# Graph attention in groups of one 128-edge tile: maxima by a segmented scan, weights per edge, denominator from a column of ones

## The diff under test

A group is now one tile, so that a block is padded to 128 edges and not to 512: 880 tiles. Eight tiles are worked on together. The maximum is taken over 128 columns for each tile; a scan over the eight maxima of a group with a reset (`restart`) where the block changes gives the running maxima, and a table made in `load_records` holds a1 for each tile and destination lane. TensorE brings a1 and the maximum back to the edges (`each`: the turned one-hot as weights and two columns), so that VectorE and ScalarE form one weight per edge and not one for each lane and edge. ScalarE makes the weighted one-hot of a tile (`aim`), and TensorE multiplies it with the gathered rows without a transpose. The table has a column of ones, so that the denominator is column 257 of the product. VectorE adds to the accumulator once per tile. The code is cut here; the functions that it replaces stand above.

```diff
-CUT_A = cut(4, 8)
+CUT_A = cut(1, 40)
+GT8 = 8
+RING = 5
+BODY = 10
...
+def gather_quads(pool, table, rows, records, s_pass, s_rows, s_out):
+    ring = RING * 2
+    for q in range(CUT_A.NT // 4):
+        s = q % ring
+        if q >= ring:
+            pool.wait_ge(s_out, (q - ring + 1) * 4)
+            pool.sem_inc(s_pass, 1)
+        for j in range(4):
+            pool.indirect_dma_start(
+                out=rows[:, s * 4 + j, :], out_offset=None, in_=table,
+                in_offset=bass.IndirectOffsetOnAxis(ap=records[:, q * 4 + j, 0:1], axis=0)).then_inc(s_rows[s], 16)
...
         @block.tensor
+            def spread(i, n, h):
+                g = i * BODY + n
+                b, s = n % RING, n % RING * 2 + h
+                wait(pe, s_hotT, g * 2 + (h - 1))
+                pe.wait_ge(s_miss, g + 1)
+                pe.wait_ge(s_rows[s], (i * (BODY // RING) + (n // RING + 1)) * 64)
+                for j in range(4):
+                    k = h * 4 + j
+                    nc.tensor.matmul(ps_a[h][:, j, :], miss[b][:, :, k], low[:], start=True, stop=False)
+                    a2 = rows[:, s * 4 + j, D + 1:D + 2].to_broadcast([P, P])
+                    ins = nc.tensor.matmul(ps_a[h][:, j, :], a2, m.ident[:], start=False, stop=True)
+                ins.then_inc(s_bc, 1)
+            def weigh(i, n, h):
+                s = n % RING * 2 + h
+                for j in range(4):
+                    t = (i * BODY + n) * GT8 + (h * 4 + j)
+                    pe.wait_ge(s_hot_w, t + 1)
+                    wait(pe, s_acc, t - 3)
+                    nc.tensor.matmul(ps_o[j][:], hot_w[j][:], rows[:, s * 4 + j, 0:D + 1], start=True, stop=True)\
+                        .then_inc(s_out, 1)
+            def each(i, n):
+                g = i * BODY + n
+                pe.wait_ge(s_hotT, g * 2 + 2)
+                pe.wait_ge(s_negm, g + 1)
+                wait(pe, s_arg, g)
+                for j in range(GT8):
+                    ins = nc.tensor.matmul(ps_e[:, j, :], hotT[j // 4][:, j % 4 * P:(j % 4 + 1) * P],
+                                           both[:, :, bass.ds(g * GT8 + (j + 1), 1)], start=True, stop=True)
+                ins.then_inc(s_each, 1)
             def body(i, first):
+                for n in range(BODY):
+                    before = (i, n - 1) if n else (i - 1, BODY - 1)
+                    for h in range(2):
+                        spread(i, n, h)
+                        if not (first and n == 0):
+                            weigh(*before, h)
+                    each(i, n)
...
+        @block.scalar
+            def aim(i, n, h):
+                g = i * BODY + n
+                act.wait_ge(s_minus, g + 1)
+                for j in range(4):
+                    k = h * 4 + j
+                    t = g * GT8 + k
+                    wait(act, s_out, t - 3)
+                    nc.scalar.activation(hot_w[j][:], miss[n % RING][:, :, k], ACT.Identity, scale=minus[n % 2][:, k:k + 1],
+                                         bias=weight[n % 2][:, k:k + 1]).then_inc(s_hot_w, 1)
+            def keep(i, n, h):
+                g = i * BODY + n
+                act.wait_ge(s_max, g * 2 + (h + 1))
+                wait(act, s_each, g)
+                nc.scalar.activation(hotT[h][:], ps_a[h][:].rearrange("p j e -> p (j e)"), ACT.Copy, scale=-1.0 / LOW, bias=1.0)\
+                    .then_inc(s_hotT, 1)
+            def exponents(i, n):
...
+                nc.scalar.activation(scale[b][:], dm[b][:], ACT.Exp).then_inc(s_scale, 1)
...
+                nc.scalar.activation(weight[b][:], arg[b][:], ACT.Exp).then_inc(s_weight, 1)
...
+                nc.scalar.activation(minus[b][:], weight[b][:], ACT.Copy, scale=-1.0).then_inc(s_minus, 1)
...
         @block.vector
+            def mark(i, n):
...
+                v.tensor_tensor(miss[n % RING][:], lanes[:], keys, ALU.not_equal).then_inc(s_miss, 1)
+            def highest(i, n, h):
+                g = i * BODY + n
+                dve.wait_ge(s_bc, g * 2 + (h + 1))
+                v.tensor_reduce(cmax[n % 2][:, h * 4:(h + 1) * 4], ps_a[h][:], AX.X, ALU.max).then_inc(s_max, 1)
+            def shift(i, n):
...
+                dve.wait_ge(s_max, g * 2 + 2)
+                ch.link(v.tensor_tensor_scan(top[b][:], m.restart[:, at], cmax[b][:], top[1 - b][:, GT8 - 1:GT8], ALU.add, ALU.max))
+                ch.link(v.scalar_tensor_tensor(tn[:], top[b][:], -1.0, both[:, 0, bass.ds(g * GT8 + 1, GT8)], ALU.mult, ALU.add))
+                v.scalar_tensor_tensor(negm, tn[:], SLOPE, tn[:], ALU.mult, ALU.min).then_inc(s_negm, 1)
...
+                ch.link(v.tensor_tensor(dm[b][:], negm, earlier, ALU.subtract))
+                v.tensor_scalar_min(dm[b][:], dm[b][:], 0.0).then_inc(s_dm, 1)
+            def exponent(i, n):
...
+                dve.wait_ge(s_each, g + 1)
+                ch.link(v.tensor_tensor(z[:], rows[:, s:s + GT8, D + 1], ps_e[:, :, 0], ALU.subtract))
+                ch.link(v.scalar_tensor_tensor(lk[:], z[:], SLOPE, z[:], ALU.mult, ALU.max))
+                wait(dve, s_weight, g - 1)
+                ch.link(v.tensor_tensor(arg[b][:], lk[:], ps_e[:, :, 1], ALU.add))
+                ch.link(v.tensor_scalar_min(arg[b][:], arg[b][:], 0.0))
+                dve.sem_inc(s_arg, 1)
+            def add(i, n, h):
+                dve.wait_ge(s_scale, i * BODY + (n + 1))
+                for j in range(4):
+                    k = h * 4 + j
+                    t = (i * BODY + n) * GT8 + k
+                    b = dve.value_load(m.etab_a[0:1, bass.ds(t, 1)], min_val=0, max_val=NB - 1)
+                    dve.wait_ge(s_out, t + 1)
+                    wait(dve, s_acc, t)
+                    acc = m.acc_all[:, bass.ds(b * AW, D + 1)]
+                    v.scalar_tensor_tensor(acc, acc, scale[n % 2][:, k:k + 1], ps_o[j][:], ALU.mult, ALU.add).then_inc(s_acc, 1)
             def body(i, first):
+                for n in range(BODY):
+                    before = (i, n - 1) if n else (i - 1, BODY - 1)
+                    highest(i, n, 0)
+                    if not (first and n == 0):
+                        add(*before, 0)
+                    highest(i, n, 1)
+                    shift(i, n)
+                    if not (first and n == 0):
+                        add(*before, 1)
+                    exponent(i, n)
+                    mark(*((i, n + 2) if n + 2 < BODY else (i + 1, n + 2 - BODY)))
...
 def prepare(nc, m, a):
+            ch.link(v.memset(tab[:, :, D:D + 1], 1.0))
...
 def load_records(nc, m):
+                nc.tensor.transpose(ps_turned[0:TL, :], m.a1n[:], m.ident[:]).then_inc(s_turned, 1)
...
+                    ins = nc.tensor.matmul(ps_table[:, part], m.ones_f[0:1, :], row[0:1, part], start=True, stop=True)
...
+                    ins = nc.tensor.matmul(ps_a1[:, part], turned[0:TL, :], of_block[0:TL, part], start=True, stop=True)
...
+                line.step(v.tensor_copy(turned[0:TL, :], ps_turned[0:TL, :]))
+                line.step(v.memset(m.both[:], 0.0))
+                line.step(v.memset(m.restart[:], 0.0))
+                dve.wait_ge(s_table, 1)
+                line.link(v.tensor_copy(table[:], ps_table[:, 0:NT]))
+                v.tensor_scalar(of_block[:], table[:], m.lane[:], None, ALU.is_equal).then_inc(s_row, 1)
+                line.link(v.tensor_tensor(m.restart[:, 1:NT], table[:, 1:NT], table[:, 0:NT - 1], ALU.not_equal))
+                line.step(v.tensor_scalar(m.restart[:, 1:NT], m.restart[:, 1:NT], LOW, None, ALU.mult))
+                dve.wait_ge(s_a1, 1)
+                line.step(v.tensor_copy(m.both[:, 0, 1:NT + 1], ps_a1[:, 0:NT]))
```

More of the change, by code:

```diff
@@ L69 @@
 ROW = 264
-LOW = -1.0e30
-FLOOR = 1.0e20
+LOW = -(2.0 ** 100)
+AW = 264
+GT8 = 8
+RING = 5
+BODY = 10
 SLOPE = 0.01
@@ L528, in attention @@
         cx = Ctx(nc, stack, "att", Arena(m.big, m.free, BIG))
[L529 to L546, removed]
@@ L547, in attention @@
-        ps_a2 = [cx.pb(f"ps_a2{p}", [P, K]) for p in range(2)]
-        ps_t = cx.pb("ps_t", [P, K])
-        ps_o = [cx.pb(f"ps_o{p}", [P, D]) for p in range(2)]
+        NT, GROUPS = CUT_A.NT, CUT_A.NT // GT8
+        rows = cx.sb("rows", [P, RING * GT8, ROW])
+        key = cx.sb("key", [P, NT + 2 * GT8], BF16)
+        lanes = cx.sb("lanes", [P, P, GT8], BF16)
+        miss = [cx.sb(f"miss{b}", [P, P, GT8], BF16) for b in range(RING)]
+        low = cx.sb("low", [P, P], BF16)
+        hotT = [cx.sb(f"hotT{b}", [P, 4 * P]) for b in range(2)]
@@ new lines, in attention @@
+        hot_w = [cx.sb(f"hot_w{b}", [P, P]) for b in range(4)]
+        cmax = [cx.sb(f"cmax{b}", [P, GT8]) for b in range(2)]
+        top = [cx.sb(f"top{b}", [P, GT8]) for b in range(2)]
+        tn = cx.sb("tn", [P, GT8])
+        dm = [cx.sb(f"dm{b}", [P, GT8]) for b in range(2)]
+        scale = [cx.sb(f"scale{b}", [P, GT8]) for b in range(2)]
+        z = cx.sb("z", [P, GT8])
+        lk = cx.sb("lk", [P, GT8])
+        arg = [cx.sb(f"arg{b}", [P, GT8]) for b in range(2)]
```

(173 more changed lines are left out.)

1 line of the change is left out of this document (added).

## What the kernel has to compute

```python
h = features @ W_layer.T + b_layer
a1 = (h @ w_a1.T + b_a1)[:, 0]
a2 = (h @ w_a2.T + b_a2)[:, 0]
v = jax.nn.leaky_relu(a1[row] + a2[col], negative_slope=LEAKY_SLOPE)
m = jax.ops.segment_max(v, row, num_segments=n)
ev = jnp.exp(v - m[row])
s = jax.ops.segment_sum(ev, row, num_segments=n)
att = ev / s[row]
out = jax.ops.segment_sum(att[:, None] * h[col], row, num_segments=n)
```

## Where the time went without the edit

| | |
|---|---|
| median of 3 runs | 6735.09 us (6734.65 to 6740.29) |
| profiled execution | 6739.8 us, span 6738.1 us |
| TensorE (PE) busy | 4895.4 us, 73% |
| VectorE (DVE) busy | 3367.3 us, 50% |
| ScalarE (ACT) busy | 1501.9 us, 22% |
| GpSimd (POOL) busy | 4343.6 us, 64% |
| first gather of the attention | 843.4 us after the start of the span |

### Its profile

How to read it: one execution, slowest core, us unless ns; L and a number is a source line. 1 busy time by engine, 2 the same in 40 slices (tenths; PEclk the granted TensorE clock), 3 DMA queues, 4 the chain that set the end, 5 groups by cost and what they waited for, 6 DMA issues and landing times. The chain is left out here.

```text
span 6738.1 us, 108063 instructions
## 1 busy us (share of the span) xinstructions
PE 4895.4 (73%) x22434; PEld 3348.4 (50%) x22435; DVE 3367.3 (50%) x10508; ACT 1501.9 (22%) x3455; POOL 4343.6 (64%) x4476
## 2 busy tenths in 40 slices
PE   5678877777776409999516888887788787833992
PEld 3453266666665409999413333333433333323992
DVE  7687666666665811111025555554555555463115
ACT  0005634444443105555200000000000000001551
POOL 5777477777776567777765777777377777702003
PEclk7759989999998559999756566666765666555996
DMA  4100044444446331111033333334333333442113
GB/s 147 36 1 1 7 104 105 107 106 105 107 106 89 115 112 37 37 37 37 19 107 108 105 105 104 104 105 101 99 105 104 105 105 105 102 128 78 36 36 123
DMA packets 312125, 569.27 MB, mean 84 GB/s; under 512 B 102616, under 2 KB 207410, under 8 KB 310592
## 3 DMA queue, kind: packets, MB, share of 16 engines
q0 software_dynamic: 192496, 409.66, 24.0%
q1 hardware_dynamic: 96048, 136.12, 5.9%
q10 hardware_dynamic: 23328, 21.24, 0.9%
HBM read 469.64 MB, written 97.06 MB: 84 GB/s over the span
## 5 line engine op out<-in xcount | busy, mean ns | idle before, releaser
L518 POOL DMA_INDIRECT all_big<-table,all_big x2784 | 2677.2, 962 | 1043.6 <-issue 846.2
L746 PE MATMUL conv_ps_o<-all_big 128*128 128x256 f32 x3520 | 1802.6, 624 | 444.4 <-DMA all_big<-table,all_big 206.4
L746 PEld LDWEIGHTS conv_ps_o<-all_big 128*128 128x128 f32 x3520 | 808.3, 282 | 1438.1 <-DVE all_big L757 1132.9
L766 DVE TENSOR_TENSOR all_big<-all_big,conv_ps_o 128x256 f32 x1760 | 741.4, 421 | 1095.8 <-PE conv_ps_o L746 992.2
L192 POOL DMA_INDIRECT list_b<-first_place_b x831 | 802.4, 966 | 303.3 <-issue 261.0
L192 POOL DMA_INDIRECT list_a<-all_big x545 | 554.2, 1017 | 216.5 <-issue 171.1
L588 PE MATMUL att_ps_o<-all_big 128*128 128x256 f32 x2048 | 534.2, 408 | 42.6 <-DVE all_denom L642 41.2
L757 DVE TENSOR_SCALAR all_big<-all_lane_row,all_big 128x128 f32<-128x128 f32 x1760 | 526.4, 299 | 14.3 <-issue 14.2
L1188 POOL DMA_INDIRECT all_big<-results,all_out_gather x150 | 161.3, 1076 | 523.6 <-PEq L1885 437.7
L588 PEld LDWEIGHTS att_ps_o<-all_big 128*128 128x128 f32 x2048 | 403.3, 208 | 98.3 <-DVE all_denom L642 45.0
L602 PE MATMUL att_ps_a<-all_ident_h,all_big 128*128 128x128 bf16 x1024 | 232.4, 227 | 264.4 <-DMA all_big<-table,all_big 234.3
(11 more groups left out here) (301 smaller groups left out, 6429.8 us busy)
## 6 DMA issues: line engine op xcount, KB each, us to landing
all_big<-table,all_big POOLq DMA_INDIRECT x2784, 2.7
slots<-pre_zeros SPq DMA_DIRECT2D x1, 13568.0 KB
ea_x<-slots SPq DMA_DIRECT2D x106, 128.0 KB
results<-ea_y ACTq DMA_DIRECT2D x106, 128.0 KB
list_b<-first_place_b POOLq DMA_INDIRECT x831, 3.2
table<-all_big SPq DMA_DIRECT2D x50, 256.0 KB
list_a<-all_big POOLq DMA_INDIRECT x545
all_big<-in_e0w SPq DMA_DIRECT2D x1, 8192.0 KB
```

The costliest lines, as they stand in the source:

```text
L518: pool.indirect_dma_start(out=rows[s][:, j, :], out_offset=None, in_=table, in_offset=bass.IndirectOffsetOnAxis(ap=records[:, u * G + j, 0 ...
L746: ins = nc.tensor.matmul(ps_o[p][:], onehot[p][:, j, :], rows[s][:, j, :], start=j == 0, stop=j == G - 1)
L766: v.tensor_tensor(acc, acc, ps_o[s % 2][:], ALU.add).then_inc(s_acc, 1)
```

## A guess before measuring

GpSimd's gathers were taken to bound the old attention, VectorE at GpSimd's pace or just above the new one; 6735 - 123 (attention) - 40 (placing) + 12 (tables) = 6584 us, between 6515 and 6700.

## On the chip

The kernel now needs 2.8% more time.

The changed kernel takes 6921.28 us (median of 4 runs, 6917.01 to 6928.5), the kernel before 6734.87 us. The ratio is 1.0276 (95% interval 1.0258 to 1.0294): it is slower by 2.8%. The profiled execution has a span of 6926.8 us against 6738.1 us, 189 us more.

The account below looks back on a forecast made before the run.

Parts of the forecast that it names:

- The prediction's own case for a slower kernel: Attention loop VectorE, ScalarE, TensorE leaves VectorE waiting 3 us more per group: 13.8 us times 110, kernel 6910 us; slower 0.11.
- GpSimd sets the pace: Attention: one gather per tile, 1.28 us each; 144 fewer take away 185 us, leaving 1,128 us, 10.3 us per eight.
- 0.2 to 0.31 us of issue ahead of an add: VectorE in the attention: issue for the block's number ahead of each add, from 72.2 us over 230 adds.
- The eight adds: VectorE, per group of eight tiles: adds at 0.48 us plus issue for the block's number, 5.4 to 6.3 us.
- some waits across engines: Attention group: allowance on VectorE's sum of 9.9 to 10.8 us, with which 10.8 us was taken.
- The short steps: VectorE, per group of eight tiles: nine tiny dependent steps at 0.2 us, 1.8 us.
- The one-hot of eight tiles: VectorE, per group: one-hot over 1,024 columns at twice the 512-column row, 1.3 us.
- the group was put at 10.8 us: Attention: 10.8 us for each of 110 groups, about 1,190 us, a gain of 123 us.
- should stay just below: TensorE in the attention loses transposes, gains small products with whole weight loads, and stays just below VectorE's group time.
- The stages ahead: Outside the attention: 40 us gained by the placing on TensorE, 12 us lost to new tables; 28 us forecast.
- The placing of edges by matmuls: TensorE ahead of the attention: 880 columns instead of 1,024, its 275 to 295 us shrink by 14%, about 40 us.
- The new tables ahead of the attention: In front of the attention: about eight passes over 880 to 1,776 columns, some 12 us more.

## Review

### Why the prediction was wrong

The prediction was 6584 us, a gain of 151 us, from 144 gathers fewer; the kernel became 186 us slower. The prediction's own case for a slower kernel had VectorE wait 3 us more per group for the way through ScalarE and TensorE, 13.8 us for each group of eight tiles and 6910 us. That is nearly what came, but the number was luck: more than half of the 3.1 us that a group took too long went away with a load in VectorE's own stream, which that case doesn't have.

**The main cause.** Each tile now has its own add into an accumulator whose block number is loaded from memory by VectorE, 880 loads ahead of an add in place of 256, one for every four tiles (before there was a second load per four tiles, for a1). The load with its address and range check takes 0.70 us of VectorE's instruction stream, and with the waits and the accumulator's address an add follows the one before after 0.99 us, though the operation takes 0.48 us. Eight of them are 7.9 us of a group of 13.9 us. With the load taken out, and the adds going to fixed blocks, an add followed an add after 0.59 us where it waited for nothing else, the group took 12.16 us and the kernel 6732.4 us, 0.9979 (0.997 to 0.9989) of the kernel before: the 2.8% of loss were gone. With the load kept and its value unused the adds were 0.88 us apart and the kernel took 6921.8 us (one run), as much as with the value used. So the load makes most of the gap; the changing block and its address make 0.11 us of it, which gained nothing by itself.

**GpSimd sets the pace: right before, wrong after.** The prediction took the gathers, 1.28 us each, as the limit of the attention. The changed kernel has 117 gathers in 200 us instead of 158, and GpSimd waits for TensorE to release rows. The gathers that were taken away were worth their 185 us only as long as GpSimd was the limit.

**The step that failed: 0.2 to 0.31 us of issue ahead of an add.** The prediction divided the "issue" time before the adds by their number in the kernel before, 72.2 us over 230. There each add came behind a maximum of 0.69 us over 512 columns, and most of the load ran under that; the row showed the part that stuck out, in the trace usually 0.18 us. The average was higher for another reason: of the 97.5 us of all idle time before these adds, 55 us lie before 29 of them, the first behind each turn of the loop. Where an add follows an add of 0.48 us, 0.50 us stick out. The eight adds, put at 5.4 to 6.3 us, take 7.9 us at 0.99 us each.

**The other terms of the group.** Two adds of a group, the first of each half, come later still: 1.13 and 0.83 us after VectorE's previous operation, 1.0 us more for the group than the usual gap. The prediction had "some waits across engines" without a number. The 1.13 us are such a wait, for TensorE's first product; the 0.83 us are the load again, and are gone when it is taken out (0.01 us). The short steps, put at 1.8 us, take 2.5 us: 1.5 from the end of the second maximum to the end of the last of its five (1310.41 to 1311.95 us) and 1.0 for the four of the exponent with the gap behind (1316.2 to 1317.2). The one-hot of eight tiles went the other way, 0.70 us and not 1.3. In all the group was put at 10.8 us and takes 13.9 us, and 110 x 3.1 = 341 us. Measured from the first gather to the division by the denominators, the attention missed its forecast by 320 us (197 us lost where 123 were to be gained), and the stages ahead missed theirs by 20, both in the profiled executions; the whole miss by the medians is 337 us.

**TensorE "should stay just below": the clock was left out.** Waiting for the one-hots, it stood 3.5 us in each group (323 us in 93 groups), and the granted clock fell from 0.95 to 0.74, a mixture of its two levels, 1.2 and 2.4 GHz; the first weighted products of a group came 0.86 us apart (seen once the load was gone). The Trainium skill describes in "TensorE: Matmul & The Clock Gate", section "HAM oscillation — how this bites in real kernels", a loop in which a wait in every turn throttles the clock again each time; there the wait is for a DMA. This trace agrees, with 3.5 us of waiting for ScalarE in each group and a granted clock of 0.74. But the clock by itself wasn't the cause of the loss: with ten products of constants in that gap it rose to 0.89 and the kernel gained only 0.4% (1.0233 of the kernel before instead of 1.0276). It is the limit behind the load: without the load the same products gave 1.1% (0.9979 to 0.9871, 6653.08 us), and most groups then took 10.57 us, near the forecast 10.8. What was then left between 6653 and the forecast 6584 is mostly some longer groups, above all one in ten where the loop turns, 15 to 19 us; their reason stays open.

**The stages ahead: 28 us forecast, 8 us measured.** The placing of edges by matmuls was to shrink with its columns, from 1,024 to 880, by 40 us. The source view has its first and last start (the durations are minimum, median and maximum), for the kernel before

```profile
L1358 PE MATMUL pre_moved<-all_big x1144: 376/378/634, 534.1 to 829.6; 128*128 128x512 f16 x191
```

and for the changed one

```profile
L1423 PE MATMUL pre_moved<-all_big x1144: 317/376/631, 537.0 to 815.2; 128*128 128x512 f16 x191
```

The 295.5 us became 278.2 us, a gain of 17 us, with a start 3 us later. VectorE's one-hot, which TensorE waits for, fell only from 0.49 to 0.45 us with the columns, a step beside it stayed at 0.25 us, and so did the exchange between the two engines. The new tables ahead of the attention cost 6 us, not 12 (from the cast of the planes to the first gather 19.7 us instead of 13.4).

**A shorter one-hot of ScalarE gained nothing.** These operations are 0.6 us each, and VectorE's first add of a group waits behind them. Reading neighbouring elements made them 0.12 us shorter, and the group stayed at 13.91 us: the adds came a little earlier, and the maxima waited as much longer for TensorE. What a larger cut would give wasn't measured.

### What to carry to other kernels

Count what an engine's instruction stream does between two operations, not only the operations: a value loaded into a register in a loop has its own time, and here a maximum of 0.69 us hid most of it, an add of 0.48 us did not. Read its price where it isn't hidden, and look at the single gaps behind an average, since some can have another reason. Before work is cut into smaller pieces ask which parts are paid per piece; here 880 adds with a load each in place of 256 cost more than 14% fewer gathers gave. A limit that is taken away in a loop through several engines can uncover the next close by, as here, so a gain is bounded by the next one, and an edit that gives little alone (the busy TensorE, 0.4%) can be worth more than twice that behind it (1.1%).

### What the runs showed that wasn't expected

The load of one number with its address and range check takes 0.70 us of VectorE's stream, more than an operation of 128 x 257 elements in float32 (0.48 us). Ten products of constants of 128x128 on TensorE, 2.4 us per group at the higher clock, made the kernel faster by 0.4% and, without the loads, by 1.1%: they fill a wait, and the clock rose (0.74 to 0.89, and 0.78 to 0.94). ScalarE's operation on 128 elements was 605 ns with every eighth 16-bit element and 486 ns with neighbours. Behind the branch at the turn of its loop VectorE's stream stood for about 3 us, in the kernel before (2.75 to 3.99 us at 29 of 31 branches, in the records of the trace) as in the changed one (2.75 to 3.32 us at 9 of 10); what it does there isn't shown.
